# A state-space layer and an expert layer in one loop of slots: the operations of each slot in another order

## The diff under test

The places within the slots at which operations stand are exchanged for those of another recorded sequence. TILE_AT moves three of the eight expert tiles of a half by one slot each. MAKES and TAKES move operations of the ring by up to three places, some into the slot before or after. The softplus pieces (`less_lost`, `plus_relu`, `dtu`) and the copies of dt to and from DRAM move by up to two slots. On each engine the operations of a slot are reordered. The tail (TAIL_AT, the late tiles) keeps its slots. No operation is added or removed.

```diff
-TILE_AT = [17, 20, 22, 24, 26, 28, 29, 31]
+TILE_AT = [17, 20, 23, 24, 26, 27, 28, 30]
@@ MAKES: slot relative to the half's first unit, place in the slot
-         (-14, 0): ["U2"], (-14, 1): ["U3"], (-12, 0): ["W2"], (-12, 4): ["W3"], (-11, 2): ["P0"], (-10, 3):
-         ["D0"], (-9, 1): ["Z0"], (-8, 1): ["Z2"], (-8, 3): ["Z1"], (-7, 0): ["Z3"], (-6, 0): ["D1"], (-2, 0):
-         ["D2"], (0, 4): ["D3"], (16, 2): ["O0"], (17, 3): ["O1"], (20, 1): ["F0"], (20, 4): ["F1"], (21, 0):
-         ["R0"], (24, 0): ["K0"]}
+         (-15, 4): ["U2"], (-14, 2): ["U3"], (-12, 0): ["W2"], (-12, 4): ["W3"], (-11, 4): ["P0"], (-10, 3): ["D0"],
+         (-9, 3): ["Z0"], (-8, 0): ["Z2"], (-8, 1): ["Z1"], (-8, 2): ["Z3"], (-6, 0): ["D1"], (-2, 4): ["D2"],
+         (1, 0): ["D3"], (16, 2): ["O0"], (17, 4): ["O1"], (20, 3): ["F0", "F1"], (21, 0): ["R0"], (23, 3): ["K0"]}
...
@@ TAKES
-         (-9, 0): ["D0", "E0"], (-9, 3): ["Z0"], (-8, 0): ["L0"], (-8, 1): ["Z2"], (-7, 0): ["Z1"], (-7, 4): ["Z3"]
-         (20, 2): ["F0"], (20, 3): ["F1"], (21, 3): ["R0"], (24, 0): ["K0"]}
+         (-9, 0): ["D0", "E0"], (-9, 3): ["Z0"], (-8, 0): ["L0", "Z2"], (-8, 1): ["Z1"], (-7, 1): ["Z3"]
+         (20, 2): ["F0"], (20, 3): ["F1"], (21, 3): ["R0"], (23, 3): ["K0"]}
...
@@ sync
-                for p, k in pieces(s, (-4, -1, 1, 6), (-10, -1, 3, 6)):
+                for p, k in pieces(s, (-5, 0, 2, 8), (-10, -1, 3, 6)):
                     store_dt(p, k)
-                if q >= 0 and front and n == 12 or s == -9:
+                if q >= 0 and front and n == 11 or s == -9:
                     load_rep(q + 1, 0, (0, 1))
...
@@ tensor
                 for item in made_in(s, 0):
                     make(item)
+                for g, k in tiles_in(s, False):
+                    tile_transpose(g, k)
+                for g, k in tiles_in(s, True):
+                    late_transpose(g, k)
                 if 0 < s <= UN * NQ:
                     weigh(s - 1)
+                for item in made_in(s, 1):
+                    make(item)
                 for g, k in tiles_in(s - 1, False):
                     gate_up(g, k)
                 for g, k in tiles_in(s - 1, True):
                     late_gate_up(g, k)
-                for item in made_in(s, 1):
-                    make(item)
-                for g, k in tiles_in(s, False):
-                    tile_transpose(g, k)
-                for g, k in tiles_in(s, True):
-                    late_transpose(g, k)
...
@@ scalar, the order of a slot
-  norm_x, take(0), second_weight, late_take, totals, keep01, squares(1), late take_y, decay(0), squares(0), decay(1),
-  take(1), take(2), gap_exp, decay(3), take_y, take(3), keep2, take(4), take_xt, decay(2), keep3, tanh, norm_x2
+  late take_y, norm_x, totals, late_take, second_weight, take(0), gap_exp, keep01, squares(0), squares(1), decay(0), decay(1),
+  take(1), take(2), decay(3), take(3), take(4), take_y, keep2, take_xt, keep3, decay(2), tanh, norm_x2
@@ vector
-                if unit:
-                    unit_last(s)
-                if unit and n in (4, 8, 12):
-                    gated(q, n // G - 1)
-                if tail and n == 0:
-                    gated(q - 1, CC - 1)
+                if tail and n == 0:
+                    gated(q - 1, CC - 1)
+                if unit and n in (4, 8, 12):
+                    gated(q, n // G - 1)
+                if unit:
+                    unit_last(s)
@@ gpsimd, the order of a slot
-  drive, add_rows, scatter, deviation, weigh, deviation2, less_lost, mean, plus_relu, round_off, dtu
+  drive, add_rows, mean, scatter, less_lost, weigh, deviation, plus_relu, dtu, round_off, deviation2
-                for p, k in pieces(s, (-8, -3, 0, 2), (-11, -1, 1, 2)):
+                for p, k in pieces(s, (-8, -3, 0, 4), (-11, -1, 1, 2)):
                     less_lost(p, k)
-                for p, k in pieces(s, (-7, -2, 0, 4), (-11, -1, 1, 4)):
+                for p, k in pieces(s, (-6, -1, 0, 4), (-11, -1, 1, 4)):
                     plus_relu(p, k)
-                for p, k in pieces(s, (-6, -2, 0, 4), (-11, -1, 1, 4)):
+                for p, k in pieces(s, (-6, -1, 1, 5), (-11, -1, 1, 4)):
                     dtu(p, k)
```

More of the change, by code:

```diff
@@ L93, in tiles_in @@
     return [BEGINS[s]] if s in BEGINS and late in (None, s >= LATE_FROM) else []
-MAKES = {(-21, 2): ["X0"], (-20, 1): ["X1"], (-20, 3): ["U0"], (-19, 4): ["U1"], (-17, 1): ["W0"], (-17, 2): ["W1"],
[4 rows of a table removed]
-TAKES = {(-20, 0): ["X0"], (-20, 2): ["X1"], (-19, 2): ["U0"], (-18, 0): ["U1"], (-17, 1): ["W0"], (-16, 1): ["W1"],
[5 rows of a table removed]
+MAKES = {(-21, 3): ["X0"], (-20, 2): ["X1"], (-20, 3): ["U0"], (-19, 4): ["U1"], (-17, 1): ["W0"], (-17, 3): ["W1"],
[3 rows of a table added]
+TAKES = {(-20, 0): ["X0"], (-20, 2): ["X1"], (-19, 2): ["U0"], (-18, 1): ["U1"], (-17, 2): ["W0"], (-16, 1): ["W1"],
[5 rows of a table added]
 MAKES0 = {(-20, 1): ["X0", "X1"], (-19, 1): ["U0", "U1"], (-18, 1): ["W0", "U2"], (-17, 1): ["W1", "U3"], (-16, 1):
@@ L586, in _ @@
                 front = 0 <= q + 1 < NQ
-                for p, k in pieces(s, (-4, -1, 1, 6), (-10, -1, 3, 6)):
[L588 to L598, removed]
                 if q >= 0 and front and n >= 12:
                     load_b(q + 1, n - 12)
+                for p, k in pieces(s, (-5, 0, 2, 8), (-10, -1, 3, 6)):
+                    store_dt(p, k)
                 if s == -12:
@@ L603, in _ @@
                         load_b(0, g)
+                for g, k in tiles_in(s + 1):
+                    load_tile(g, k)
                 if q == NQ - 1 and n in (4, 5, 6, 7, 9, 10, 13, 14):
                     load_late((4, 5, 6, 7, 9, 10, 13, 14).index(n))
-                if 0 <= q < NQ and n in (0, 4, 8):
-                    load_rep(q, n // G + 1, (0, 1))
-                if q >= 0 and front and n == 12 or s == -9:
[L609 to L613, removed]
                 if n == 0 and 0 <= q < NQ:
                     load_c(q, G - 1)
[L616 to L619, removed]
+                for g, k in tiles_in(s - 1, False):
+                    load_down(g, k)
                 if q == NQ - 1:
@@ L623, in _ @@
                             no_tokens(e)
+                if n == 2 and 0 <= q - 1 < NQ:
+                    store_x2(q - 1)
+                if q >= 0 and front and n == 11 or s == -9:
+                    load_rep(q + 1, 0, (0, 1))
+                if 0 <= q < NQ and n - 1 in (0, 4, 8):
+                    load_rep(q, (n - 1) // G + 1, (2, 3))
+                if front and n >= 13:
+                    load_c(q + 1, n - 13)
+                if n == 7 and 2 <= q + 2 < NQ:
+                    load_x(q + 2)
+                if q >= 0 and front and n == 8 or s == -13:
+                    store_bc(q + 1)
+                if 0 <= q < NQ and n in (0, 4, 8):
+                    load_rep(q, n // G + 1, (0, 1))
+                if q >= 0 and front and n - 1 == 11 or s == -9:
+                    load_rep(q + 1, 0, (2, 3))
+                for g, k in tiles_in(s + 1, False):
+                    load_expert(g, k)
             sp.wait_ge(s_add, 16 * TILES)
@@ L1100, in _ @@
                 q, n = s // UN, s % UN
+                for g, k in tiles_in(s - 4, True):
+                    take_y(g, k)
                 for p in ahead(s, 12, -9):
                     norm_x(p)
+                for p in ahead(s, 9, -19):
+                    totals(p)
+                for g, k in tiles_in(s - 3, True):
+                    late_take(g, k)
+                for p in range(NQ):
+                    if s == ALL[p].swap + 1:
+                        second_weight(p)
                 for item in taken_in(s, 0):
@@ L1105, in _ @@
                 for p in range(NQ):
[L1106 to L1111, removed]
+                    if s == UN * (p + 1) + (7 if p < NQ - 1 else 6):
+                        gap_exp(p)
                 if 0 <= s < UN * NQ and q % 2 == 0:
                     keep01(s)
+                for p in ahead(s, 9, -16):
+                    squares(0, p)
                 if n == 3 and 0 <= q - 1 < NQ:
                     squares(1, q - 1)
-                for g, k in tiles_in(s - 4, True):
-                    take_y(g, k)
                 if 0 <= s + 1 < UN * NQ:
                     decay(s + 1, 0)
-                for p in ahead(s, 9, -16):
-                    squares(0, p)
                 if 0 <= s + 1 < UN * NQ:
@@ L1127, in _ @@
                     take(item)
-                for p in range(NQ):
-                    if s == UN * (p + 1) + (7 if p < NQ - 1 else 6):
-                        gap_exp(p)
                 if 0 <= s + 1 < UN * NQ:
                     decay(s + 1, 3)
+                for item in taken_in(s, 3):
+                    take(item)
+                for item in taken_in(s, 4):
+                    take(item)
                 for g, k in tiles_in(s - 3, False):
                     take_y(g, k)
-                for item in taken_in(s, 3):
```

(35 more changed lines are left out.)

## The computation

```python
def layer1(x):                       # on _layernorm(x), added to x
    xn = (x - mu) * rsqrt(var + 1e-05) * ln_g + ln_b
    u, z = split(einsum('bld,ed->ble', xn, W_in), 2)
    u_c = silu(causal_depthwise_conv(u, conv_w) + conv_b)       # 4 taps
    dt, Bm, Cm = split(einsum('bld,ed->ble', u_c, W_xp), [16, 32])
    dt = softplus(einsum('blr,dr->bld', dt, W_dt) + b_dt)
    A = -exp(A_log)                                             # (512, 16)
    # h = exp(dt*A) * h + (dt*u) * B ; y = sum over states of h*C, + u*D
    y = selective_scan(u_c, dt, A, Bm, Cm, D) * silu(z)
    return x + einsum('ble,de->bld', y, W_out)

def layer2(x):                       # on _layernorm(x), added to x
    w, idx = top_k(x @ router_w + router_b, k=2); w = softmax(w)
    # rows sorted by expert, then for the rows of each expert
    ff = (silu(rows @ we_gate[e]) * (rows @ we_up[e])) @ we_down[e]
    return zeros.at[token].add(ff * w)
```

## The kernel as it stood

| | before |
|---|---|
| median of three runs | 2284.62 us (2284.24 to 2291.43) |
| profiled execution, its own time | 2288.1 us |
| span of the profile | 2285.8 us |
| TensorE busy | 1772.3 us, 78% |
| VectorE busy | 1895.2 us, 83% |
| ScalarE busy | 1807.1 us, 79% |
| GpSimd busy | 1935.4 us, 85% |
| granted clock of TensorE, mean | 0.899 |
| DMA, mean | 162 GB/s |

### Its profile

The page is one execution under the profiler, slowest core; times in us unless marked ns, Lnnn a source line. Parts: engine busy times, 40 slices in busy tenths (PEclk is TensorE's granted clock), DMA queues, the critical chain, the costliest instruction groups (busy, mean ns, idle before and its releaser), DMA issues.

```text
span 2285.8 us, 32608 instructions
## 1 busy us (share of the span) xinstructions
PE 1772.3 (78%) x7694; PEld 916.3 (40%) x7694; DVE 1895.2 (83%) x2462; ACT 1807.1 (79%) x3754; POOL 1935.4 (85%) x1190
## 2 busy tenths in 40 slices
PE   5666757597878879687888878787887978766687
PEld 2212313143444435343434435343543534343444
DVE  0389998899988998898998898899898998999622
ACT  5889788888888888988898788888888888773333
POOL 1488898899989998998989898898989999998445
PEclk9788979798989989898999989899999989886899
DMA  1545555477778767777877767677876777697642
GB/s 58 129 103 132 113 125 121 112 170 179 173 174 200 178 170 172 183 175 172 200 178 197 160 179 177 161 175 177 217 168 173 185 181 185 160 236 214 176 94 32
DMA packets 217980, 369.35 MB, mean 162 GB/s; under 512 B 31040, under 2 KB 86592, under 8 KB 217664
## 3 DMA queue, kind: packets, MB, share of 16 engines
q1 hardware_dynamic: 192208, 333.56, 59.4%
q0 software_dynamic: 25584, 33.71, 7.6%
HBM read 285.05 MB, written 83.01 MB: 161 GB/s over the span
## 4 chain that ended last, share of the span: by engine, by line
POOL 23%; issue 23%; PE 20%; ACT 18%; DVE 9%; DMA 5%; POOLq 0%; ACTq 0%; DVEq 0%; SPq 0%
POOL arena L1417 8%; DVE dA L1180 5%; ACT dA L1039 5%; DMA out<-yt,xt 5%; POOL arena L1425 4%; PE ring L650 4%; POOL out L1471 3%; POOL sorted_x L1458 3%; PE ring L658 2%; DVE arena L1180 2%; PE yps L746 2%; POOL arena L1440 1%; POOL arena L1435 1%; PE p_g L778 1%; ACT L972 1%
## 5 line engine op out<-in xcount | busy, mean ns | idle before, releaser
L1417 POOL TENSOR_TENSOR arena<-arena,b_bc 128x2048 f32<-128x2048 f32 x256 | 998.5, 3900 | 79.1 <-PE yps L746 79.0
L1039 ACT ACTIVATE dA<-arena,a_s 128x512 f32<-128x512 f32 x1024 | 680.7, 684 | 116.8 <-DVE arena L1189 71.0
L1180 DVE TENSOR_TENSOR_SCAN dA<-dA,arena 128x512 f32<-128x512 f32 x384 | 454.5, 1214 | 161.0 <-ACT dA L1039 111.6
L1180 DVE TENSOR_TENSOR_SCAN dA<-dA,carry,arena 128x512 f32<-128x512 f32 x384 | 477.5, 1274 | 52.9 <-POOL arena L1417 35.9
L746 PE MATMUL yps<-arena,const_s 128*32 128x512 f32 x2048 | 316.3, 694 | 60.1 <-POOL arena L1425 38.1
L1425 POOL TENSOR_TENSOR arena<-arena,c_bc 128x511 f32<-128x511 f32 (+1 forms) x256 | 335.1, 1309 | 28.9 <-DVE arena L1180 27.2
L1189 DVE TENSOR_TENSOR arena<-dA,c_bc 128x1024 f32<-128x1024 f32 x256 | 313.7, 1225 | 8.8
L642 PE MATMUL ring<-arena 128*128 128x512 f32 x488 | 266.0, 672 | 59.7 <-ACT arena L939 24.5
L778 PEld LDWEIGHTS p_g<-xT,w_e 128*128 128x128 f32 x1680 | 218.4, 210 | 128.5 <-issue 128.5
L650 PE MATMUL ring<-arena 128*128 128x512 f32 x480 | 232.3, 628 | 35.4 <-ACT arena L939 13.7
L778 PE MATMUL p_g<-xT,w_e 128*128 128x128 f32 x1680 | 238.3, 300 | 22.0 <-DVE hT L1329 22.0
(11 more groups left out here) (194 smaller groups left out, 3001.3 us busy)
## 6 DMA issues: line engine op xcount, KB each, us to landing
arena<-dt_d SPq DMA_DIRECT2D x512, 256.0 KB, 6.7
w_e<-in_w_moe SPq DMA_DIRECT2D x105, 512.0 KB, 5.9
dt_d<-arena SPq DMA_DIRECT2D x128, 256.0 KB, 2.4
w_e<-in_w_moe SPq DMA_DIRECT2D x105, 256.0 KB, 7.7
b_bc<-bc_d SPq DMA_DIRECT2D x256, 64.0 KB, 2.3
c_bc<-bc_d SPq DMA_DIRECT2D x256, 64.0 KB, 5.3
xt<-sorted_x SPq DMA_DIRECT2D x120, 129.0 KB, 3.6
xs<-in_x SPq DMA_DIRECT2D x16, 512.0 KB, 4.4
```

The source lines that it names most:

```text
L1039: act.activation(dA[:, j, :], rep_dt[:, c % 2, j, :], ACT.Exp, scale=a_s[:, n, j:j + 1]).then_inc(s_exp, 1)
L1180: return dve.tensor_tensor_scan(out_ap, dA[:, j, :], hs[:, u % 3, j, :], init, ALU.mult, ALU.add)
L1417: pool.tensor_tensor(hs[:, u % 3], rep_dtu[:, c % 2], b_bc[:, g, :].unsqueeze(1).to_broadcast([P, J, T]), ALU.mult).then_inc(s_dbu, 1)
```

## Measured

The edit hardly moved the run time (-0.26%).

The changed kernel takes 2282.13 us, the median of 19 runs (2276.44 to 2291.56), against 2288.3 us for the kernel before in 19 runs (2283.49 to 2296.1). The ratio is 0.9974, with a 95% interval of 0.9963 to 0.9986: some 6 us faster, where 4 us slower had been forecast. The profiled execution has a span of 2283.5 us, against 2285.8 us.

The account below looks back on a forecast made before the run. No engine bounds every slot: GpSimd, ScalarE and VectorE fill the scatter slots, TensorE the few before, and the scans pace the loop. -11 + 13 + 2 = +4 us on 2284.6, about 2288 us; range 2250 to 2320 us.

Parts of the forecast that it names:

- The ring, +13 us: ScalarE, having taken K0, sits through a projection like the 1.88 us one; half reaching the scans over 14 halves: +13 us.
- The gating, +2 us: On VectorE, gating moved ahead of the last product delays it by under a microsecond four times in 16 slots: +2 us.
- The row add, -11 us: Late row add leaves GpSimd's slot 10; VectorE's drive-product wait could fall 1.61 us, 14 times; half counted: -11 us.
- The deviation behind `weigh`: Five small operations on GpSimd go behind `weigh`; listed in what the change gives, without a size of its own.
- The crowded tiles: Three expert tiles in a row at slots 10 to 12 crowd that stretch: +0 to +10 us, none counted.
- The other side: TensorE's lighter slots 6 and 7 save a third of 74.1 us, plus 22 us: 2240 us; faster by over 0.3%: 0.36.

## Review

### Why the prediction was wrong

The forecast added three terms, each read from one slot: -11 us for a row add leaving GpSimd's slot 10, +13 us for K0 (the ranks by which rows are placed) and Z0 (a projection) at one place of the ring, the one PSUM bank through which projections go, +2 us for the gating ahead of the last product, in all +4 us on 2284.6. Measured is a ratio of 0.9974 (0.9963 to 0.9986), 6 us less. The size of the whole was near by luck; the direction was not right, two of the three terms had the wrong sign, and adding them was not sound: put back one at a time in the changed kernel, the three parts cost 16, 10 and 18 us, 44 in all, where the whole change gave 6.

**Main cause of the outcome.** The change is made of parts that only fit each other, and it lands near where it began. The new tile slots alone, on the old orders, cost 4.47% (1.0408 to 1.0486); everything else of the change without the tile slots costs 1.78% (1.0156 to 1.0200); together they give 0.26% less. The largest step in joining them is ScalarE's order: with tile slots alone the ratio is 1.0447, with the tiles' transposes moved too 1.0350, with ScalarE's order too 1.0108, and with the rest 0.9974.

**Where the net 6 us lie stays open.** In one trace each, the first three halves ended 9.1 us earlier (at 454.5 us, not 463.6), the twelve after them took 1557.4 us before and 1559.3 after, and the last half and the stretch behind it took 1.6 and 3.3 us more. The early gain is not shown to be the work of any one part: with the ring's K0 and Z pieces put back the fourth half started at 463.4 us and with the gating put back at 461.7, but with the tile slots put back, which changes nothing in the first 44 slots, it started at 462.8 as well. The late cost goes with the tile slots: the stretch behind the last unit took 146.5 and 146.8 us in the two kernels with the old slots and 148.9 to 152.0 in the nine with all or nearly all of the new ones, in one trace each.

**TensorE's clock was left out, in the forecast and in the sums above.** In the first 44 slots, with the same instructions, the changed kernel took 333.4 us and the kernel with the tile slots put back 340.4; one group of eight matmuls took 3.70 us in a slot with a granted clock of 1.00 (2.4 GHz) and 5.40 us in the same slot at 0.74, a mean with a part at 1.2 GHz, and the slot behind it 9.9 and 13.1 us. Over the whole kernel the mean clock was 0.899 before and 0.893 after, 0.879 with the tile slots alone, 0.878 with the transposes moved too and 0.905 with ScalarE's order too, so the 2.4 points that ScalarE's order gave came together with a higher clock; the clock alone does not set the time, as that kernel is still 1.1% slower than before. In 66 runs of the unchanged kernel before, the 18 with a mean clock of 0.891 or less have a median of 2294.8 us and the 9 with 0.897 or more one of 2285.2, a wider gap than the 6 us at issue. A part can thus cost time by its waits or by the clock at which the matmuls around it run; no run here separates the two.

**The ring, +13 us: the step that failed.** The prediction said that ScalarE, having taken K0, must sit through a projection, and that half of this reaches the scans. The first part is true: its wait for the Z projections went from 5.5 to 42.0 us. The second is not: the scans' wait for the decays of ScalarE was 53.6 us before and 53.1 after. And ScalarE's wait for the ranks (K0) went from 28.3 to 4.0 us, which was left out of the sum; the placing of the rows on VectorE and the scatter on GpSimd hang on K0. With K0 and the four Z pieces put back the changed kernel was 0.45% slower (ratio to before 1.0019, 1.0003 to 1.0036), ScalarE waited 44.3 us for the ranks, VectorE 13.5 us, and GpSimd's scatter 21.6 us for the placed rows, against 4.5. By this run the term is some -10 us, not +13; that the earlier ranks carry all of it was not isolated.

**The gating, +2 us: wrong sign too.** Its new wait of 16.1 us for the state sums looked like a cost, but with the gating put back the kernel took 2301.58 us, 0.8% or 18 us more than the changed one. Between the two traces 8.4 us of this lie in the twelve halves after the third, and 7.2 in the first three, where the clock differs too. The output projection of the half waits for the last gating, and ScalarE now takes its result at the first place of a slot; with the later gating it waited 39.5 us there, against 21.5. That this wait carries all of the 18 us was not isolated.

**The row add, -11 us: right mechanism, undersized.** The prediction said that VectorE's wait for the drive product, in front of slot 12 of a half, falls when the row add leaves. It fell from 3.87 to 2.50 us a half, and with this one tile put back to slot 6 it was 4.40 us and the kernel 0.7% slower, 16 us. The loss that I had set against it, the add coming back a slot later, has a counterpart: slots 12 and 13 are each 1.3 us longer. That the softplus piece `plus_relu` (1.27 us) came into GpSimd's slot 10 was missed; with the old tile slots it and the row add stand there together, and the wait is 4.93 us.

**The deviation behind `weigh`: nothing.** The prediction named these five small operations of GpSimd, which now run after its product with C, as a part of what the change gives; with them put back alone the ratio was 0.9966 (0.9951 to 0.9981), no different from the changed kernel's.

**The crowded tiles, counted as nothing.** The prediction gave three tiles in a row 0 to 10 us and counted none of it. This is where adding terms breaks down. A tile's result on ScalarE waits for the transpose of the tile three slots on. With the new slots on the old orders this was 74.3 us in 33 places, each ending 0.08 to 0.09 us behind the transpose. And GpSimd waited 31.0 us in 13 places for a weight that ScalarE wrote behind a silu, a wait that the row add had covered in part. The two are 1.7 and 1.2 us in the trace before and absent in the one after, so neither could be read from them.

**The other side**, lighter slots 6 and 7 on TensorE giving a third of the 74.1 us that GpSimd waited for the state sums, and 2240 us in all, did not come: GpSimd's wait for the sums fell to 62.9 us, 11 us, and the twelve middle halves did not get shorter in the trace.

### What to carry to other kernels

In a schedule in which four engines are each 78 to 85% busy, a part of a reordering cannot be priced by itself: here single parts cost up to 4.5%, and the whole gave 0.3%. Before moving one operation out of a slot, ask what its duration had covered (the row add of 1.6 us hid GpSimd's wait for a weight of ScalarE, which was 2.4 us once the add was gone), and which in-order neighbour on another engine holds the same bank. A new wait, like the gating's, may be the price of releasing a longer chain sooner; put it back alone before calling it a cost. And before a gain in one stretch of a trace is put down to an edit, look for a variant whose instructions in that stretch are the same: here one such pair differed by 7.0 us in 44 slots.

### What was not expected of the hardware

A table load of ScalarE with the silu behind it, in the kernel with the tile slots alone, timeline of ScalarE:

```profile
1100.04 0.36 ACT L1096 ACTIVATE th<-p_g 128x256 f32<-128x256 f32 x1
1100.42 1.28 ACT L980 ACT_TABLE_LOAD   x1
1101.72 1.91 ACT L980 ACTIVATE sz<-sz 128x2048 f32<-128x2048 f32 x1
```

From the end of the operation before to the start of the silu lie 1.32 us, and over the 191 loads of this run the median of that time is 1.31 us. The Trainium skill, page "ScalarE: Activation LUTs", section "What ACT_TABLE_LOAD costs", gives about 1283 ns for the load and about 1380 ns of drain, 2.66 us for a switch. The load agrees (1.28 us); the drain does not show as time between operations here, and the measurement decides.
